# Macaron block: norm 2 scaled on ScalarE, one VectorE operation for the shift, all call lists reordered

**Profiler page.** How to read it: one execution, slowest core, us unless ns; L and a number is a source line. 1 busy time by engine, 2 the same in 40 slices (tenths; PEclk the granted TensorE clock), 3 DMA queues, 4 the chain that set the end, 5 groups by cost and what they waited for, 6 DMA issues and landing times.

```text
span 101.4 us, 2202 instructions; the slowest of 8 cores (100.2 to 101.4 us)
## 1 busy us (share of the span) xinstructions
PE 95.9 (95%) x772; PEld 87.5 (86%) x772; DVE 76.2 (75%) x204; ACT 64.5 (64%) x127; POOL 40.1 (40%) x53
## 2 busy tenths in 40 slices
PE   5999699999999999999989999999999999999990
PEld 3789579999989999899866997989589999999980
DVE  0469499997571999899999989999696765451681
ACT  5034899699898934979993399594773502285500
POOL 7120208409659000994962370796047420000000
PEclk9999999999999999999999999999999999999999
DMA  1999999100000000000000000000000000000014
GB/s 38 185 254 299 334 285 331 78 0 0 3 3 6 0 0 0 0 6 0 0 0 0 6 3 0 0 0 3 6 0 0 0 0 0 6 0 0 0 66 141
DMA packets 2864, 5.21 MB, mean 51 GB/s; under 512 B 419, under 2 KB 1571, under 8 KB 2854
## 3 DMA queue, kind: packets, MB, share of 16 engines
q1 hardware_dynamic: 2854, 5.08, 17.0%
HBM read 4.56 MB, written 0.52 MB: 50 GB/s over the span
## 4 chain that ended last, share of the span: by engine, by line
PE 75%; DMA 7%; DVE 6%; issue 4%; ACT 3%; SPq 2%; DVEq 0%
PE bank L265 49%; PE bank L946 7%; DMA stage_ab<-in_wa 7%; PE bank L896 4%; PE bank L786 3%; PE bank L440 3%; DVE decay L796 2%; PE bank L534 2%; PE bank L892 2%; ACT L748 1%; PE bank L823 1%; SPq L982 1%; DVE acc L619 1%; SPq L975 1%; DVE xdt L830 1%
## 5 line engine op out<-in xcount | busy, mean ns | idle before, releaser
L502 ACT ACTIVATE hidf<-bank,prm 128x256 f32<-128x256 f32 x32 | 13.1, 471 | 9.0 <-PE bank L265 6.1
L265 PE MATMUL bank<-wb_hi,hid_hi 128*128 128x256 f32 x64 | 18.1, 283 | 0.0
L265 PE MATMUL bank<-xt_hi,wa_hi 128*128 128x256 f32 x64 | 17.1, 290 | 0.9 <-DVE wa_lo L302 0.9
L265 PE MATMUL bank<-wb_lo,hid_hi 128*128 128x256 f32 x64 | 17.9, 279 | 0.0
L265 PE MATMUL bank<-wb_hi,hid_lo 128*128 128x256 f32 x64 | 17.9, 279 | 0.0
L265 PE MATMUL bank<-xt_hi,wa_lo 128*128 128x256 f32 x64 | 16.4, 279 | 0.0
L619 DVE SCALAR_TENSOR_TENSOR acc<-bank,prm,acc 128x255 f32<-128x255 f32 (+5 forms) x30 | 13.6, 469 | 2.1 <-ACT acc L603 2.1
L515 DVE TENSOR_TENSOR hid_lo<-hidf,hid_hi 128x512 fp32r<-128x512 f32 x14 | 10.2, 739 | 6.2 <-ACT hid_hi L509 6.2
L265 PEld LDWEIGHTS bank<-xt_hi,wa_hi 128*128 128x128 f32 x64 | 12.0, 188 | 1.7 <-ACT hidf L502 1.0
L265 PE MATMUL bank<-xt_lo,wa_hi 128*128 128x256 f32 x64 | 12.7, 280 | 0.0
L265 PEld LDWEIGHTS bank<-wb_hi,hid_hi 128*128 128x128 f32 x64 | 12.0, 188 | 0.1
(11 more groups left out here) (130 smaller groups left out, 225.1 us busy)
## 6 DMA issues: line engine op xcount, KB each, us to landing
stage_ab<-in_wa SPq DMA_DIRECT2D x4, 256.0 KB, 6.4
stage_ab<-in_wb SPq DMA_DIRECT2D x2, 512.0 KB, 7.6
stage_io<-in_win SPq DMA_DIRECT2D x1, 640.0 KB, 10.4
X<-in_x SPq DMA_DIRECT2D x2, 256.0 KB, 4.3
stage_io<-in_win SPq DMA_DIRECT2D x2, 256.0 KB, 10.2
stage_io<-in_wout SPq DMA_DIRECT2D x1, 512.0 KB, 10.6
out<-X SPq DMA_DIRECT2D x4, 128.0 KB, 1.9
cst<-in_cst SPq DMA_DIRECT2D x1, 192.5 KB, 10.3
```

Of the source, the lines that this page charges most:

```text
L265: ins = pe.matmul(dst, lhs(a, k), rhs(b, k), start=begin and n == 0, stop=end and n == len(passes) - 1)
L502: ins = a.activation(hidf[n % 2][:, m, :], src[:, m * SEQ:(m + 1) * SEQ], func, bias=prm[:, Q_B0 + 2 * p + m:Q_B0 + 2 * p + m + 1])
```

**Timings so far.**

| | us |
|---|---|
| time before, median of 3 | 103.11 (102.97 to 103.69) |
| the profiled execution's own time | 103.15 |
| its span, slowest core | 101.4 (cores 100.2 to 101.4) |
| TensorE matmul busy | 95.9 (95%) |
| VectorE busy | 76.2 (75%) |
| ScalarE busy | 64.5 (64%) |
| GpSimd busy | 40.1 (40%) |
| granted TensorE clock, all cores | 0.999 to 1.000 |

**Computes.**

```python
def ffn(x):                       # two experts, hard choice by the sign of a dot product
    h0 = gelu(x @ W0a.T + b0a); out0 = h0 @ W0b.T + b0b      # 256 -> 512 -> 256
    h1 = relu(x @ W1a.T + b1a); out1 = h1 @ W1b.T + b1b
    return where(top_expert == 0, out0, out1)

def mixer(u):                     # 8 heads of 64, state of 16
    gate, xBC, dt = split(u @ W_in)
    xBC = silu(causal_conv4(xBC) + conv_b)
    x, B, C = split(xBC)
    dt = softplus(dt + dt_bias); dA = exp(-dt * exp(A_log))
    h[t] = h[t-1] * dA[t] + (dt[t] * x[t]) B[t];  y[t] = h[t] C[t] + D_skip * x[t]
    y = rms_norm(y * silu(gate)) * norm_w
    return y @ W_out

x = x + 0.5 * ffn(layernorm(x))
x = x + mixer(layernorm(x))
x = x + 0.5 * ffn(layernorm(x))
```

**Change tried.** Norm 2 is scaled and shifted by ScalarE (act_normed), as norm 3 already was, and no longer by VectorE (dve_normed). The shift, minus mean times rstd, is one VectorE operation on 128x2 values instead of two GpSimd operations. The call lists of TensorE, ScalarE, VectorE and GpSimd are reordered, and with them the order in which each PSUM bank is filled; the transfers keep their order. The numbers of calls of each kind are otherwise the same. The lists beyond what is shown are reordered in the same manner.

```diff
-NORMED_BY_ACT = (3,)
+NORMED_BY_ACT = (2, 3,)
...
 PSUM_FILLS = [
-    [("T", 0), ("L1", 0, 1), ("L2", 0, 0, 0), ("L2", 1, 0, 0), ("X", 0, 1), ("DEC", 0, 1, 1), ("PX", 0, 1),
...
+    [("T", 0), ("L1", 0, 0), ("WG",), ("L1", 0, 3), ("L2", 0, 0, 0), ("L2", 1, 1, 0), ("X", 0, 1), ("X", 1, 0),
...
-        ln = {e: sem(f"norm_{e}") for e in ("bn", "mv", "veps", "rstd", "shift0", "shift", "xn", "xn_act", "xhi")}
+        ln = {e: sem(f"norm_{e}") for e in ("bn", "mv", "veps", "rstd", "shift", "xn", "xn_act", "xhi")}
...
-        def pool_shift(g, n):
-
-            g.wait_ge(ln["rstd"], n + 1)
-            g.tensor_tensor(veps[:, n, :], mv[:, n, :, 0], rstd[:, n, :], ALU.mult).then_inc(ln["shift0"], 1)
-            g.wait_ge(ln["shift0"], len([m for m in NORMED_BY_ACT if m <= n]))
-            g.tensor_scalar(veps[:, n, :], veps[:, n, :], -1.0, None, ALU.mult).then_inc(ln["shift"], 1)
+        def dve_shift(v, n):
+
+            v.wait_ge(ln["rstd"], n + 1)
+            v.scalar_tensor_tensor(out=veps[:, n, :], in0=mv[:, n, :, 0], scalar=-1.0, in1=rstd[:, n, :], op0=ALU.mult,
+                                   op1=ALU.mult).then_inc(ln["shift"], 1)
...
         def _(pe):
-            for n in range(0, 26):
+            for n in range(0, 24):
                 pe_warm(pe, n)
             pe_turn(pe, 0)
-            for n in range(26, 40):
+            for n in range(24, 40):
                 pe_warm(pe, n)
             pe_first(pe, 0, 0)
             pe_first(pe, 0, 1)
+            pe_gate_rows(pe)
+            pe_turn(pe, 1)
             pe_first(pe, 0, 2)
-            pe_turn(pe, 1)
-            pe_gate_rows(pe)
             pe_first(pe, 0, 3)
             pe_first(pe, 1, 1)
             pe_first(pe, 1, 0)
+            pe_second(pe, 0, 0, 0)
             pe_second(pe, 0, 1, 0)
-            pe_second(pe, 0, 0, 0)
-            pe_second(pe, 0, 0, 2)
             pe_second(pe, 0, 0, 1)
             pe_second(pe, 0, 1, 1)
+            pe_second(pe, 0, 0, 2)
             pe_second(pe, 0, 0, 3)
             pe_second(pe, 0, 1, 2)
             pe_second(pe, 0, 1, 3)
             pe_first(pe, 1, 2)
             pe_first(pe, 1, 3)
+            pe_second(pe, 1, 0, 0)
             pe_turn(pe, 2)
+            pe_second(pe, 1, 0, 1)
             pe_second(pe, 1, 1, 0)
+            pe_bcdt(pe, 0)
             pe_second(pe, 1, 1, 1)
-            pe_bcdt(pe, 0)
+            pe_dt(pe, 0)
             pe_pair(pe, 0, 'X', 0)
-            pe_dt(pe, 0)
-            pe_second(pe, 1, 0, 0)
+            pe_second(pe, 1, 1, 2)
+            pe_pair(pe, 0, 'X', 1)
             pe_second(pe, 1, 0, 2)
-            pe_second(pe, 1, 0, 1)
-            pe_second(pe, 1, 1, 2)
             pe_second(pe, 1, 0, 3)
             pe_second(pe, 1, 1, 3)
-            pe_pair(pe, 0, 'X', 1)
+            pe_decay(pe, 0, 0, 1)
+            pe_sums(pe, 0)
             pe_pair(pe, 0, 'G', 0)
             pe_bc(pe, 0)
-            pe_sums(pe, 0)
-            pe_decay(pe, 0, 0, 1)
             pe_decay(pe, 0, 0, 0)
+            pe_decay(pe, 0, 1, 1)
+            pe_decay(pe, 0, 1, 0)
             pe_turn(pe, 3)
             pe_pair(pe, 0, 'G', 1)
             pe_bcdt(pe, 1)
-            pe_decay(pe, 0, 1, 1)
-            pe_decay(pe, 0, 1, 0)
+            pe_pair(pe, 1, 'X', 0)
+            pe_dt(pe, 1)
             pe_cpt(pe, 0)
-            pe_pair(pe, 1, 'X', 0)
-            pe_px(pe, 0, 1)
             pe_px(pe, 0, 0)
             pe_pair(pe, 1, 'X', 1)
+            pe_px(pe, 0, 1)
             pe_state(pe, 0)
-            pe_dt(pe, 1)
             pe_y(pe, 0, 0)
...
             act_warm(a)
             act_wa_hi(a, 0)
+            act_ident4(a)
             act_xt_hi(a, 0)
             act_wa_hi(a, 1)
-            act_ident4(a)
             act_wa_hi(a, 2)
             act_hidden(a, 0, 0)
             act_wa_hi(a, 3)
-            act_bias_hi(a)
             act_hidden_hi(a, 0, 0)
             act_wb_hi(a, 0)
+            act_gate_rows(a)
             act_wb_hi(a, 1)
+            act_bias_hi(a)
             act_xt_hi(a, 1)
+            act_hidden(a, 0, 1)
+            act_hidden_hi(a, 0, 1)
+            act_hidden(a, 0, 2)
             act_wb_hi(a, 2)
+            act_hidden(a, 0, 3)
+            act_hidden_hi(a, 0, 2)
+            act_hidden_hi(a, 0, 3)
             act_wb_hi(a, 3)
-            act_hidden(a, 0, 1)
-            act_hidden(a, 0, 2)
-            act_hidden_hi(a, 0, 1)
-            act_hidden_hi(a, 0, 2)
-            act_gate_rows(a)
-            act_hidden(a, 0, 3)
-            act_hidden_hi(a, 0, 3)
+            act_hidden(a, 1, 1)
+            act_wi_hi(a, 0)
             act_hidden(a, 1, 0)
             act_hidden_hi(a, 1, 0)
-            act_wi_hi(a, 0)
+            act_clip(a)
             act_wi_hi(a, 1)
-            act_hidden(a, 1, 1)
             act_wi_hi(a, 2)
-            act_wi_hi(a, 3)
-            act_clip(a)
+            act_hidden_hi(a, 1, 1)
             act_hidden(a, 1, 2)
-            act_hidden_hi(a, 1, 1)
+            act_normed(a, 2)
             act_hidden_hi(a, 1, 2)
             act_xt_hi(a, 2)
             act_hidden(a, 1, 3)
             act_hidden_hi(a, 1, 3)
             act_dt_rows(a, 0)
             act_conv(a, 0, 0)
-            act_wi_hi(a, 4)
+            act_e(a, 0)
             act_conv(a, 0, 1)
             act_conv(a, 0, 2)
-            act_e(a, 0)
-            act_silu_bc(a, 0)
             act_conv(a, 0, 3)
             act_conv(a, 0, 4)
+            act_wi_hi(a, 3)
             act_dA(a, 0)
+            act_wi_hi(a, 4)
+            act_silu_bc(a, 0)
+            act_decays(a, 0)
+            act_bc(a, 0)
             act_normed(a, 3)
             act_xt_hi(a, 3)
-            act_bc(a, 0)
-            act_decays(a, 0)
             act_silu_x(a, 0, 0)
-            act_gate(a, 0, 1)
-            act_dt_rows(a, 1)
             act_silu_x(a, 0, 1)
             act_conv(a, 1, 0)
+            act_dt_rows(a, 1)
             act_conv(a, 1, 1)
...
             dve_veps(v, 0)
             dve_normed(v, 0)
+            dve_wa_lo(v, 0)
             dve_clip(v)
-            dve_wa_lo(v, 0)
             dve_xt_lo(v, 0)
             dve_wa_lo(v, 1)
             dve_stats(v, 1, 0)
             dve_stats(v, 1, 1)
             dve_moments(v, 1)
             dve_veps(v, 1)
+            dve_gate_row(v)
+            dve_normed(v, 1)
             dve_wa_lo(v, 2)
             dve_wa_lo(v, 3)
-            dve_normed(v, 1)
-            dve_gate_row(v)
+            dve_gate(v, 0)
             hidden_lo(v, 0, 0)
             wb_lo(v, 0)
+            dve_masks(v, 0)
+            dve_xt_lo(v, 1)
             dve_bias_lo(v)
-            dve_xt_lo(v, 1)
+            hidden_lo(v, 0, 1)
             wb_lo(v, 1)
-            hidden_lo(v, 0, 1)
             hidden_lo(v, 0, 2)
-            dve_gate(v, 0)
+            hidden_lo(v, 0, 3)
+            dve_half(v, 0, 0)
+            dve_half(v, 0, 1)
             dve_gate(v, 1)
-            dve_masks(v, 0)
-            hidden_lo(v, 0, 3)
+            dve_masks(v, 1)
+            dve_add(v, 0, 0)
             hidden_lo(v, 1, 0)
-            dve_half(v, 0, 0)
-            dve_add(v, 0, 0)
-            dve_half(v, 0, 1)
             dve_stats(v, 2, 0)
             dve_add(v, 0, 1)
             dve_stats(v, 2, 1)
             dve_moments(v, 2)
             dve_veps(v, 2)
-            dve_normed(v, 2)
+            dve_shift(v, 2)
             hidden_lo(v, 1, 1)
+            dve_half(v, 1, 0)
             dve_xt_lo(v, 2)
+            dve_half(v, 1, 1)
+            dve_dt_raw(v, 0)
+            dve_dt_abs(v, 0)
             dve_tap(v, 0, 0, 1)
-            dve_tap(v, 0, 0, 2)
-            dve_dt_raw(v, 0)
-            dve_tap(v, 0, 0, 3)
-            dve_dt_abs(v, 0)
-            dve_tap(v, 0, 1, 1)
             dve_dt_step(v, 0, 0)
             dve_dt_step(v, 0, 1)
-            dve_masks(v, 1)
+            dve_tap(v, 0, 0, 2)
             dve_dt_step(v, 0, 2)
+            dve_dt_step(v, 0, 3)
+            dve_tap(v, 0, 0, 3)
+            dve_dt_step(v, 0, 4)
+            dve_dt_step(v, 0, 5)
+            dve_dt_step(v, 0, 6)
+            dve_tap(v, 0, 1, 1)
+            dve_dt_step(v, 0, 7)
+            dve_dt_step(v, 0, 8)
             dve_tap(v, 0, 1, 2)
-            dve_dt_step(v, 0, 3)
+            dve_dt_step(v, 0, 9)
+            dve_dt_step(v, 0, 10)
             dve_tap(v, 0, 1, 3)
-            dve_dt_step(v, 0, 4)
+            dve_dt_step(v, 0, 11)
             dve_tap(v, 0, 2, 1)
-            dve_dt_step(v, 0, 5)
-            dve_half(v, 1, 0)
-            dve_dt_step(v, 0, 6)
-            dve_dt_step(v, 0, 7)
-            dve_half(v, 1, 1)
-            dve_dt_step(v, 0, 8)
+            dve_dt_step(v, 0, 12)
+            dve_tap(v, 0, 2, 2)
+            dve_tap(v, 0, 3, 1)
             dve_add(v, 1, 0)
-            dve_dt_step(v, 0, 9)
+            dve_add(v, 1, 1)
             dve_stats(v, 3, 0)
-            dve_dt_step(v, 0, 10)
-            dve_add(v, 1, 1)
-            dve_dt_step(v, 0, 11)
```

(165 more changed lines are left out.)

**Outcome.** New time over old: 1.0052, so slower.

The kernel after took 103.46 us (median of 12 runs, 103.15 to 105.21) against 102.95 us (12 runs, 102.48 to 103.69) for the kernel before: a ratio of 1.0052, 95% interval 1.0032 to 1.0072. It is slower by about 0.5 us, where 0.3 us less was forecast.

A forecast was written before the change was run, and what follows sets the result against it. The prediction took TensorE to bound the kernel almost from end to end, so only stalls could be won back. Its terms, 0.3 + 0.5 - 0.5 = 0.3 us gained, gave 102.8 us, range 101.6 to 104.1.

The forecast's parts named there:

- The scan stage was called even: First scan stage: 0.5 us gained as dA no longer waits behind a table load, 0.5 us lost by later loads.
- The start was called 0.3 us gained: Third first-layer weight block: second turn and gate row now precede it; only 0.3 us of its 0.9 us wait counted gained.
- Norm 2 on ScalarE: Norm 2: 0.74 us leaves VectorE, about 1.08 us plus a shift goes to ScalarE; worth nothing by itself.
- The second half: Second half of the kernel: already limited by TensorE, so it should stay.
- The slower way that was named: Three loads, 3.84 us, delay norm 3; TensorE waits over 0.7 us at third turn and X transposes: 104.5 us.

**Why the prediction was wrong.**

**The main cause.** The first scan stage lost 0.64 us on equal work: from the second turn to the first y matmul the median core took 23.19 us before, and 23.00 us after with 0.83 us of matmuls moved out of it. A second profile of the kernel after, on another chip, gave 23.00 us again. The new lists put three ScalarE table loads of 1.28 us each into one nearly unbroken chain from 36.8 to 48.6 us, where one of them had stood ahead of 2.8 us of idle time. Norm 3, the third turn, the activated X and last the dt rows wait in that chain, and TensorE stood 0.56 us for the dt rows on every core, a wait that the kernel before doesn't have. With two of the loads taken out (B and C of sequence 0 copied and not activated) the stretch fell by 0.35 us and the time by 0.4 us; that was won up to the third turn, and the wait for the dt rows stayed, at 0.55 to 0.67 us. With the transposes of X put ahead of that wait the stretch fell by 0.26 us, but the time did not fall, as the stage behind it grew by 0.9 us.

So two places are shown, of 0.35 and 0.26 us, which would be nearly all of the 0.64 us if they add; both edits together were not run. What is not shown is how much of the 0.35 us is owed to the new places of the loads: the kernel before was not run without them, and there too dA stood behind one. Nor is ScalarE the only limit: VectorE was busy 11.85 of these 12.1 us, and its scan frees a PSUM bank for the CP transpose in the same instant as the dt rows arrive, as moving the dt transposes behind the CP transpose showed (0.15 us slower, not faster).

The same window of core 4, first in the kernel before, then in the kernel after (busy us of TensorE, its weight loads, VectorE, ScalarE, GpSimd); ScalarE has 2 us more to do in it:

```profile
36.50:48.60 12.10, 11.96 (x102) 11.53 (x101) 11.81 (x28) 9.19 (x17) 7.44 (x9) 1.00 0.00 1
...
36.50:48.60 12.10, 11.54 (x93) 10.55 (x92) 11.85 (x29) 11.14 (x20) 8.37 (x8) 1.00 0.01 1
```

The Trainium skill, page ScalarE: Activation LUTs, section What ACT_TABLE_LOAD costs, gives about 1283 ns for the load and 1380 ns more for a drain, 2.66 us a switch. The trace agrees on the load, and not on the drain: the load of 39.03 us is followed by its activation at 40.33 us, and begins 0.02 us after the work ahead of it. The measured 1.28 us decides.

**The scan stage was called even, and this step failed.** The prediction counted 0.5 us gained, because dA no longer waits behind a table load, and 0.5 us lost by the loads behind it. The mechanism of the loss was named rightly, down to the loads and the third turn, but not the place of the longest wait, the dt transposes. The gain was booked wrongly, and in its place the stage lost 0.64 us. The 0.55 us of idle time that was seen in this stage did not hang on dA. It was mostly a wait for xdt, a VectorE product, 0.41 us on every core of the kernel before, where TensorE stood 0.15 us for dA at most:

```profile
50.99 0.43 PE L857 MATMUL bank<-xdt,bw 128*32 128x128 f32 x8 [0.41 <-DVE xdt L830]
```

dA did come early, and TensorE went into the decay transposes at 38.8 us on core 4, without a wait and 2.6 us earlier than on that core before. But that only brought forward matmuls which would have been done anyway: the stage ends with the first y matmul, and that hangs on the activated X, on xdt and on the bank of the CP transpose, which ScalarE and VectorE deliver later. Early work on TensorE counts only if the last input comes earlier too.

**The start was called 0.3 us gained.** This term stood on a 0.9 us wait for a weight block, read from the slowest core. No other core of that profile of the kernel before had it: there the block's low half was ready by 11.4 us, and at 11.9 us on the one core. In the second profile of the kernel after a wait for that half was back, at 0.2 to 0.3 us on three cores. What did change on all cores was overlooked: two warm-up matmuls more behind the first turn, and the first FFN block in the bank that the turn still held, 1.95 to 2.17 us. With both put back the distance was 1.95 us again, and with the warm-up alone about 2.09 us. In the time these 0.22 us could not be found: the kernel before with this start came to a ratio of 0.9999 (0.9976 to 1.0023), and the kernel after without it was 0.1 us faster than with it. Whether a slowest core that waits for a late block absorbs them is open.

**The first FFN layer.** On equal work it gained 0.3 us on the median core of the first profile, which has the size that the prediction gave, but not its reason. The gain isn't stable. In the second profile of the same kernel the median core took 0.47 us more (20.05 against 19.58 us), part of it by the waits for the split of the first weights; the rest is not traced. On one core a wait for the second weights came on top. In the new order VectorE and GpSimd start their splits of the second weights about 0.13 us apart, and where GpSimd came first, VectorE's took 1.8 us and not 0.68 us.

**Norm 2 on ScalarE.** It was called worth nothing, and the runs agree: with it back on VectorE the stretch behind the second turn changed by 0.1 us or less, and the time by 0.06 us against a kernel that differs also by two warm-up matmuls.

**The second half** was said to stay as it was. It did: from the first y matmul to the last matmul the median core took 46.82 us before and 46.76 us after.

**The slower way that was named** had the three loads keep ScalarE from norm 3, with TensorE waiting over 0.7 us twice, and 104.5 us. It was the right one in kind, and its 1.4 us nearly three times too large. TensorE waited 0.56 us once, in front of the dt transposes, and in no other gap of this stage over 0.15 us.

**What to carry to other kernels.**

Before a reordering of an engine that is nearly full is called a gain, follow the last input of the stage's last consumer, and not the wait that the new order removes. A table load ahead of idle time delays little (the kernel before had one ahead of 2.8 us of it) and can cost something in a chain that TensorE waits for (here 0.35 us for two loads of 2.56 us), so place each load by what ScalarE does in the microseconds around it. Read a wait on every core before it is booked as a gain: the 0.9 us that only the slowest core showed came from its late transfer.

**What the runs showed of the hardware that was not expected.**

GpSimd and VectorE held each other up by more than the work of the one held, and it hung on which began first and by how much. A GpSimd sum of 128x128 took 0.47 us or 1.41 us, the latter on all eight cores once a single TensorE call had been moved. It then began 0.39 us ahead of VectorE's product of two SBUF operands and ended 0.34 us after it. A VectorE difference of 128x512 took 0.68 us or 1.82 us, the latter where GpSimd had begun 0.03 us ahead with the same kind of operation; VectorE's then ended 0.55 us after GpSimd's.

The Trainium skill, page SBUF — State Buffer, section Who interferes with whom, says that a VectorE instruction with two SBUF inputs contends with a GpSimd instruction that reads SBUF, and that "Issue order, not op shape, decides who blocks." The difference agrees: the same two shapes took 1.82 us or 0.68 us on VectorE by who began first. The sum agrees that the operations contend, 1.41 against 0.47 us, but there GpSimd began first and was still the one held, so beginning first did not protect it. Removing 0.26 us of TensorE's wait thus went with 0.9 us more in the stretch behind it.
